# Perceiver block on eight cores: first stage reordered, context tiles 4 and 5 loaded by themselves, tokens loaded from ScalarE's queue

**Profile.** One profiled execution on the slowest core, in us unless ns is written; L12 is line 12 of the kernel. 1 busy time (PEld: TensorE's weight loads), 2 busy tenths in 40 slices (PEclk: granted clock), 3 DMA queues, 4 the chain that ended last, 5 costly groups with the idle time before them and its releaser, 6 DMA issues.

```text
span 145.4 us, 3080 instructions; the slowest of 8 cores (144.3 to 145.4 us)
## 1 busy us (share of the span) xinstructions
PE 139.1 (96%) x1262; PEld 135.9 (93%) x1262; DVE 115.2 (79%) x211; ACT 86.0 (59%) x146; POOL 16.3 (11%) x36
## 2 busy tenths in 40 slices
PE   7999989999999999999999999999999979999991
PEld 7889979999999999999999999999999969986991
DVE  0358065889789999888399999999979949888874
ACT  4086164968488487851476595346395466985700
POOL 4300000000000000031000002079500010220000
PEclk9999999999999999999999999999999999999999
DMA  4699999999300000007999800061433400000001
GB/s 75 191 315 318 305 340 314 345 325 316 131 2 5 0 0 0 5 0 237 239 279 320 365 7 5 0 219 70 137 156 88 203 0 5 0 0 5 0 5 36
DMA packets 4333, 19.47 MB, mean 134 GB/s; under 512 B 480, under 2 KB 992, under 8 KB 2400
## 3 DMA queue, kind: packets, MB, share of 16 engines
q1 hardware_dynamic: 4320, 19.28, 41.3%
HBM read 19.15 MB, written 0.13 MB: 133 GB/s over the span
## 4 chain that ended last, share of the span: by engine, by line
PE 79%; DMA 8%; DVE 5%; SPq 3%; issue 2%; ACT 1%; DVEq 0%
PE ps L458 10%; PE ps L452 10%; PE ps L453 10%; PE ps L418 10%; PE ps L422 9%; PE ps L414 9%; DMA ct_raw<-in_ctx_t 8%; PE ps L340 5%; PE ps L352 3%; PE ps L525 3%; PE ps L489 2%; SPq L276 1%; PE ps L364 1%; PE ps L389 1%; SPq L283 1%
## 5 line engine op out<-in xcount | busy, mean ns | idle before, releaser
L452 PE MATMUL ps<-p_hi,cr_hi 128*128 128x264 f32 x120 | 30.7, 287 | 0.0
L453 PE MATMUL ps<-p_hi,cr_lo 128*128 128x264 f32 x120 | 30.4, 284 | 0.0
L453 PEld LDWEIGHTS ps<-p_hi,cr_lo 128*128 128x128 f32 x120 | 22.7, 189 | 0.0
L452 PEld LDWEIGHTS ps<-p_hi,cr_hi 128*128 128x128 f32 x120 | 22.6, 188 | 0.0
L414 PE MATMUL ps<-qp_hi,ct_hi 128*128 128x264 f32 x128 | 21.3, 287 | 0.3 <-ACT sc L723 0.3
L418 PE MATMUL ps<-qp_hi,ct_lo 128*128 128x264 f32 x128 | 21.0, 285 | 0.3 <-DVE ct_lo L942 0.3
L422 PE MATMUL ps<-qp_lo,ct_hi 128*128 128x264 f32 x128 | 20.8, 284 | 0.0
L458 PE MATMUL ps<-p_lo,cr_hi 128*128 128x264 f32 x120 | 19.5, 285 | 0.0
L723 ACT ACTIVATE sc<-ps 128x264 f32<-128x264 f32 x32 | 12.3, 389 | 11.5 <-PE ps L422 10.6
L418 PEld LDWEIGHTS ps<-qp_hi,ct_lo 128*128 128x128 f32 x128 | 17.7, 188 | 0.5 <-DVE ct_lo L942 0.5
L414 PEld LDWEIGHTS ps<-qp_hi,ct_hi 128*128 128x128 f32 x128 | 17.6, 188 | 0.5 <-ACT sc L723 0.5
(11 more groups left out here) (215 smaller groups left out, 239.5 us busy)
## 6 DMA issues: line engine op xcount, KB each, us to landing
cr_raw<-in_ctx_r SPq DMA_DIRECT2D x4, 1024.0 KB, 24.0
ct_raw<-in_ctx_t SPq DMA_DIRECT2D x3, 1024.0 KB, 14.5
wq_sb<-in_wq SPq DMA_DIRECT2D x4, 256.0 KB, 6.6
wkt_sb<-in_wkt SPq DMA_DIRECT2D x4, 256.0 KB, 9.1
w_q_sb<-in_w_q SPq DMA_DIRECT2D x1, 1024.0 KB, 7.1
w_k_sb<-in_w_k SPq DMA_DIRECT2D x1, 1024.0 KB, 10.7
wv_sb<-in_wv SPq DMA_DIRECT2D x1, 1024.0 KB, 14.0
wo_sb<-in_wo SPq DMA_DIRECT2D x1, 1024.0 KB, 17.3
```

The costliest lines, as they stand in the source:

```text
L452: pe.matmul(o, cr_hi[:, t, d], hi, start=t == 0, stop=False)
L453: pe.matmul(o, cr_lo[:, t, d], hi, start=False, stop=False)
```

**Starting point.**

| | before |
|---|---|
| time, median of 3 runs | 147.15 us (147.11 to 147.37) |
| profiled execution, its own time | 147.26 us |
| span of its slowest core (core 3); all cores | 145.4 us; 144.3 to 145.4 us |
| TensorE matmul busy | 139.1 us, 96% of the span |
| VectorE, ScalarE, GpSimd busy | 79%, 59%, 11% |
| data moved between 7 and 25 us | 286 to 350 GB/s in most slices |
| chain that ended last, by engine | PE 79%, DMA 8% (all of it the load of `ct_raw`), DVE 5%, SyncE's queue 3% |

**Computes.**

```python
# x (2, 128, 512), ctx (2, 2048, 512), 16 heads of 32, fp32
x = x + xattn(layernorm(x), ctx, ctx)     # softmax(q k^T / sqrt(32)) v, with Wq, Wk, Wv, Wo and their biases
x = x + attn(layernorm(x))                # within a token: softmax(q) (softmax(k) v^T), over 16 heads
x = x + ffn(layernorm(x))                 # sigmoid(W_r xr) * (W_v relu(W_k xk)^2), xr and xk mixed with the token before
```

**Patch.** Tokens are issued from ScalarE's queue. The transfer of context tiles 2 and 3 is cut in two, and that of tiles 4 to 7 too. `cen0` is 128 columns wide where it was 96, and so are the query matmuls. The key weights are laid out by head group, and `absorbed` takes one group at a time, each with its own waits. Five warm-up matmuls (each two instructions) stand ahead of the means where there were six, four behind them where there were three, and two behind the variances, while the two ahead of `absorbed` are gone; the variances come ahead of all queries. VectorE makes the `hi` part of context tile 0. The first two logits tiles are interleaved in `first_logits`.

```diff
-WARM_UPS = 6
+WARM_UPS = 5
...
-CT_LOADS = ((0, 1), (1, 2), (2, 4), (4, 8), (8, 12), (12, 16))
-CT_PARTS = ((0, 1), (1, 2), (2, 4), (4, 6), (6, 8), (8, 10), (10, 12), (12, 14), (14, 16))
-CT_AT = (0, 0, 2, 4, 6, 7, 8, 10)
+CT_LOADS = ((0, 1), (1, 2), (2, 3), (3, 4), (4, 6), (6, 8), (8, 12), (12, 16))
+CT_PARTS = ((0, 1), (1, 2), (2, 3), (3, 4), (4, 6), (6, 8), (8, 10), (10, 12), (12, 14), (14, 16))
+CT_AT = (0, 0, 1, 2, 4, 6, 7, 8, 10)
 LATE_QUERIES = 3
...
         wq_sb = place("wq_sb", [P, KT, KT, P])
-        wkt_sb = place("wkt_sb", [P, HALVES, 2, MPH, D // 2])
+        wkt_sb = place("wkt_sb", [P, HALVES, MPH, D])
...
-        cen0 = place("cen0", [P, KT, TP])
+        cen0 = place("cen0", [P, KT, P])
...
-        part_of = {a: i + 1 for i, (a, b) in enumerate(CT_PARTS)}
+        part_of = {a: i for i, (a, b) in enumerate(CT_PARTS)}
...
         def _(sp):
-            sp.dma_start(x_cols[:, :], x).then_inc(S["in_x"], 16)
             def query_weights(m):
...
-            def key_weights(h, part):
-                sp.dma_start(wkt_sb[:, h, part, :, :], wkt[h, part]).then_inc(in_wkt[2 * h + part], 16)
+            def key_weights(h, i):
+                sp.dma_start(wkt_sb[:, h, i, :], wkt[h, i]).then_inc(in_wkt[MPH * h + i], 16)
...
             key_weights(0, 1)
-            for i in range(3):
+            for i in range(4):
                 context_t(i)
...
             query_weights(3)
-            context_t(3)
+            context_t(4)
+            context_t(5)
             key_weights(1, 0)
             key_weights(1, 1)
-            for i in range(4, len(CT_LOADS)):
+            for i in range(6, len(CT_LOADS)):
                 context_t(i)
...
                     pe.wait_ge(S["qp_lo_set"], 2)
-                pe.wait_ge(S["q_set"], (h + 1) * MPH)
-                for kt in range(KT):
-                    if kt % 2 == 0:
-                        pe.wait_ge(in_wkt[2 * h + kt // 2], 16)
-                    for i in range(MPH):
-                        m = h * MPH + i
-                        last = pe.matmul(ps[:, 4 + kt, i * GC:(i + 1) * GC], wkt_sb[:, h, kt // 2, i, kt % 2 * P:kt % 2 * P + P],
+                for i in range(MPH):
+                    m = h * MPH + i
+                    pe.wait_ge(S["q_set"], m + 1)
+                    pe.wait_ge(in_wkt[m], 16)
+                    for kt in range(KT):
+                        last = pe.matmul(ps[:, 4 + kt, i * GC:(i + 1) * GC], wkt_sb[:, h, i, kt * P:kt * P + P],
                                          q_blk[:, m, :, :].rearrange("p j t -> p (j t)"), start=True, stop=True)
...
                 o, c = ps[:, n % 2, 0:HC], slice(h * HC, h * HC + HC)
-                for ins in ((0, 1), (2, 3)) if h == t == 0 else (range(KT),):
-                    if t == 0:
-                        pe.wait_ge(S["qp_hi_set"], 2 * h + (2 if ins[-1] == KT - 1 else 1))
-                    for kt in ins:
-                        pe.matmul(o, ct_hi[:, t, kt, :], qp_hi[:, kt, c], start=kt == 0, stop=False)
-                    if h == 0 and t in part_of:
-                        pe.wait_ge(S["ct_lo_set"], part_of[t])
-                    for kt in ins:
-                        pe.matmul(o, ct_lo[:, t, kt, :], qp_hi[:, kt, c], start=False, stop=False)
+                if t == 0:
+                    pe.wait_ge(S["qp_hi_set"], 2 * h + 2)
+                for kt in range(KT):
+                    pe.matmul(o, ct_hi[:, t, kt, :], qp_hi[:, kt, c], start=kt == 0, stop=False)
+                if h == 0 and t in part_of:
+                    pe.wait_ge(S["ct_lo_set"], part_of[t] + 1)
+                for kt in range(KT):
+                    pe.matmul(o, ct_lo[:, t, kt, :], qp_hi[:, kt, c], start=False, stop=False)
                 for kt in range(KT):
...
                 last.then_inc(S["qk_mm"], 1)
+            def first_logits():
+                def product(t, w, x, ins, first=False):
+                    for kt in ins:
+                        last = pe.matmul(ps[:, t, 0:HC], w[:, t, kt, :], x[:, kt, 0:HC], start=first and kt == 0,
+                                         stop=x is qp_lo and kt == KT - 1)
+                    return last
+                early, late = range(KT // 2), range(KT // 2, KT)
+                pe.wait_ge(S["ct_first_hi"], 1)
+                pe.wait_ge(S["qp_hi_set"], 1)
+                product(0, ct_hi, qp_hi, early, True)
+                pe.wait_ge(S["qp_hi_set"], 2)
+                product(0, ct_hi, qp_hi, late)
+                pe.wait_ge(S["ct_lo_set"], 1)
+                product(0, ct_lo, qp_hi, range(KT))
+                pe.wait_ge(S["ct_hi_set"], 1)
+                product(1, ct_hi, qp_hi, range(KT), True)
+                pe.wait_ge(S["qp_lo_set"], 1)
+                product(0, ct_hi, qp_lo, early)
+                pe.wait_ge(S["qp_lo_set"], 2)
+                product(0, ct_hi, qp_lo, late).then_inc(S["qk_mm"], 1)
+                pe.wait_ge(S["ct_lo_set"], 2)
+                product(1, ct_lo, qp_hi, range(KT))
+                product(1, ct_hi, qp_lo, range(KT)).then_inc(S["qk_mm"], 1)
...
                 for kt in ins:
-                    last = pe.matmul(ps[:, Q_BANKS[m], m * TP:(m + 1) * TP], wq_sb[:, m, kt, :], cen0[:, kt, :],
+                    last = pe.matmul(ps[:, Q_BANKS[m], m * P:(m + 1) * P], wq_sb[:, m, kt, :], cen0[:, kt, :],
                                      start=kt == 0, stop=kt == KT - 1)
...
             feature_means(1, x_t[:, :, :]).then_inc(S["mean_mm"], 1)
-            warm_up(WARM_UPS // 2)
+            warm_up(WARM_UPS - 1)
+            variances(0, 2)
+            warm_up(2)
             pe.wait_ge(S["cen_set"], 1)
             pe.wait_ge(S["zero_set"], 1)
-            queries(0, range(1))
-            variances(0, 2)
-            queries(0, range(1, KT))
-            for m in range(1, MPH):
+            for m in range(MPH):
                 queries(m)
-            warm_up(WARM_UPS // 3)
             absorbed(0)
...
-            for t in range(NKT):
+            first_logits()
+            for t in range(2, NKT):
                 logits(0, t)
...
+            act.dma_start(x_cols[:, :], x).then_inc(S["in_x"], 16)
             act.wait_ge(S["eps_set"], 1)
...
             load_table(ACT.Exp)
-            context_t_high(0)
             absorbed_high(0, 0)
...
             def context_t_low(i):
-                dve.wait_ge(S["ct_hi_set"], i + 1)
+                if i:
+                    dve.wait_ge(S["ct_hi_set"], i)
+                else:
+                    dve.wait_ge(in_ct[0], 16)
+                    dve.tensor_copy(ct_hi[:, 0:1, :, :], ct_raw[:, 0:1, :, :]).then_inc(S["ct_first_hi"], 1)
+                    dve.wait_ge(S["ct_first_hi"], 1)
                 o = slice(*CT_PARTS[i])
...
                 dve.wait_ge(S["q_mm"], m + 1)
-                link(dve.tensor_tensor(q_raw[:, m, :], tokens(Q_BANKS[m])[:, m, :], std0[:, 3, :], ALU.mult))
+                link(dve.tensor_tensor(q_raw[:, m, :], ps[:, Q_BANKS[m], m * P:m * P + TQ], std0[:, 3, :], ALU.mult))
                 dve.wait_ge(S["dve_chain"], head_of_set)
...
-            pool.memset(cen0[:, :, TQ:TP], 0.0).then_inc(S["zero_set"], 1)
+            pool.memset(cen0[:, :, TQ:P], 0.0).then_inc(S["zero_set"], 1)
...
-        "wkt": tiles(a["L0_xattn_Wk"].T).reshape(P, HALVES, MPH, 2, D // 2).transpose(1, 3, 0, 2, 4),
+        "wkt": tiles(a["L0_xattn_Wk"].T).reshape(P, HALVES, MPH, D).transpose(1, 2, 0, 3),
```

More of the change, by code:

```diff
@@ L230, in perceiver @@
             "in_x in_const eps_set avg_set ones_set pad_set dve_chain act_chain mix_set bk_set "
-            "res_set mean_mm cen_set sq_set var_set var_mm std_set q_mm q_set qp_mm qp_hi_set qp_lo_set c_mm "
+            "res_set mean_mm cen_set sq_set var_set var_mm std_set ct_first_hi q_mm q_set qp_mm qp_hi_set qp_lo_set c_mm "
             "c_set ct_hi_set ct_lo_set cr_hi_set cr_lo_set qk_mm s_set top_set tr_mm dg_set bc_mm sub_set p_set "
```

**After the run.** The kernel now needs 1.3% more time.

| | before | after |
|---|---|---|
| time, median of 6 runs each | 147.26 us | 149.16 us (148.48 to 149.49) |
| ratio, after to before | | 1.0128 (95% interval 1.0098 to 1.0159) |
| spans of the cores in the profiled execution | 144.3 to 145.4 us | 145.1 to 147.4 us |
| TensorE matmul busy, slowest core | 139.1 us | 140.3 us |

The change makes the kernel slower by 1.3%, about 1.9 us. (The ratio is taken without disturbed executions, such as one of 161.51 us of the kernel before.)

What follows compares the result with a forecast made beforehand. TensorE, busy 96% of the span, was taken as the bound. Core 3 gains 1.1 + 0.3 = 1.4 us, core 4 only 0.3, both ending near 144.0; the slowest falls 1.3 to 1.4, giving 145.8 us, range 145.2 to 146.6.

Steps and rivals of the forecast that it cites:

- five fillers for six let the means begin some 0.3 us ahead of 3.72: At the start: with five warm-up matmuls for six, the means begin some 0.3 us ahead of 3.72 us.
- the strongest way to the other side: Tokens on ScalarE's queue land later, means slip over a microsecond, tiles 4 and 5 still late: 147.6 us; slower 0.04.
- what is won or lost in the first 22 us reaches the end whole: Behind logits tile 5 TensorE waits for almost nothing until the tail, so savings in the first 22 us reach the end.
- the stall of 1.1 us at logits tile 4: On core 3 tile 5 starts 1.1 us late; with tiles 4 and 5 landing about 1.6 us earlier, that goes.
- 128 columns in place of 96 cost nothing: In the query matmuls: 128 columns cost nothing, as a pass of 132 columns takes the same 0.117 us.
- the second high part of the absorbed queries: It ends at 11.77 us and holds the first logits; claimed to end about 0.3 to 0.5 us earlier.
- the slowest core sets the time: Across cores: core 3 falls from 145.4 to 144.0 us, core 4 from 144.3 to near 144.0; slowest falls 1.3 to 1.4.
- the forecast's own 0.3 us at the start: The gain at the kernel's start, 0.3 us, counted for core 3 and as all that core 4 gains.

**Why the prediction was wrong.**

Forecast were 145.8 us and a gain of 0.9%; measured were 149.16 us and a loss of 1.3% (ratio 1.0128, 1.0098 to 1.0159).

**The main cause is where the tokens are issued.** On ScalarE's queue they are issued at the same moment as the first 256 KB of query weights on SyncE's, and land 3.7 to 4.7 us later; as the first load of SyncE's queue, in the kernel before, they land after 1.9 to 2.5 us. With the tokens alone put back on SyncE's queue the changed kernel took 146.10 us, ratio 0.9988 to the kernel before; with the tokens alone moved in the kernel before, it took 147.92 us, ratio 1.0092. With SyncE's loads held back until the tokens were there, these landed after 1.9 us from ScalarE's queue too.

**The step that failed** is "five fillers for six let the means begin some 0.3 us ahead of 3.72": one warm-up matmul fewer should let TensorE's first work on the tokens, the means, start sooner. It took the landing time of the old queue and looked at the fillers (the warm-up matmuls) alone. The means began 0.8 to 1.7 us later, at 4.5 to 5.45 us. The prediction did name the late tokens as the strongest way to the other side, but gave slower a chance of 0.04, and 147.6 us for it, 1.6 us below what was measured: it priced the slip once, with "over a microsecond", and left out the slow pace that follows TensorE's pause.

**The loss has a second part that the prediction didn't see.** After the pause in which TensorE waits for the tokens it keeps its slow pace for longer on most cores. On the slowest core the first sixteen query passes took 3.02 us, where on core 5 of the same execution they took 1.95. Core 7 had its tokens 0.6 us before core 0, but its passes took 3.06 us against 1.95, and it ended 0.8 us later. With ten fillers ahead of the means instead of five TensorE had no pause, the means began at 4.8 to 5.4 us, no earlier than in the changed kernel, the passes took 1.95 us on all cores, and the kernel took 147.20 us, ratio 1.0043. From 1.0128 to 1.0043 are 0.85%, about 1.2 us: that part is the pace, as little else changed. From there to 0.9988 are 0.55%, about 0.8 us: that is the late start of the means, and in it stands some time in which the longer fill itself ran past the landing of the tokens. The shares are rough: the ratios have intervals of about 0.3% on either side, and the first was taken in other runs than the two others. In the kernel before, with only the tokens moved, three cores whose means began 0.3 to 1.1 us later but whose passes were fast ended at 144.2 to 144.4 us, like the cores of the kernel before. What decides how long the slow pace lasts on a core stays open.

**The other steps, one by one.**

- That what is won or lost in the first 22 us reaches the end whole was right: from the start of tile 5 to the end the cores before and after show the same 123.9 us.
- That the stall of 1.1 us at logits tile 4 would go was right: tile 4 took 1.45 us after, and 1.45 to 1.47 on all eight cores when only the transfer of tiles 4 to 7 was cut in two. Its size for the whole kernel was too big. That cut alone took 146.22 us and was worth 0.3% (0.9938 to 0.9998). In the runs beside it the slowest core of the kernel before stood mostly at 144.6 to 145.1 us, and the kernel took 146.66 us; in the forecast's trace it stood at 145.4, and the kernel took 147.26. Whether the cut would have been worth more there was not measured.
- That 128 columns in place of 96 cost nothing was right: sixteen passes load in 1.87 us in both.
- That the second high part of the absorbed queries, and so the first logits, comes 0.3 to 0.5 us earlier was passed on seven of eight cores once the tokens were on SyncE's queue: it ended 0.3 to 1.2 us earlier, at 10.4 to 11.5 us. The eighth waited for its key weights until 9.2 us and was later than before, at 12.1. Little of this reached the time. In that profile the cores ended at 143.3 to 144.8 us; the slowest was the one with the late key weights, and another waited for context tile 0, which landed at 10.0 us. Against the cut transfer alone (146.22 us) the reordering on top (146.10 us) shows no difference that can be told. So with the tokens in their old place the forecast gain of 0.9% was not there either.
- That the slowest core sets the time was said, and then only cores 3 and 4 were priced. Core 0 of the same trace stood at 144.9 us with no stall, as its tile 4 took 1.45 us (start of tiles 4 and 5):

```profile
19.48 0.55 PEld L414 LDWEIGHTS ps<-qp_hi,ct_hi 128*128 128x128 f32 x4
...
20.93 0.55 PEld L414 LDWEIGHTS ps<-qp_hi,ct_hi 128*128 128x128 f32 x4
```

  It had waited earlier, for tiles 2 and 3, which landed at 12.9 us; the forecast has no term for that, though the change cuts that transfer too. By the forecast's own 0.3 us at the start core 0 would have ended at 144.6, so the slowest core could fall by 0.8 us and not by 1.4.

The Trainium skill, in its page "DMA: Bandwidth & Descriptors", section "Issuing engines are not separate DMA queues", says that loads started by ScalarE, SyncE or GpSimd run on the same 16 DMA engines and interleave. The runs agree: in one microsecond of core 3 after both queues moved packets, 128 and 111 (shown below), and the tokens landed after 1.9 us alone and 3.7 to 4.7 us beside the weights.

**What to carry to other kernels.**

The load that everything waits for goes first in the queue that carries the bulk, and nothing is issued beside it on another queue at the same moment: a second queue saves an issue slot (0.4 us here), but its load shares the DMA engines with the rest, and that cost 0.9% in the one kernel (1.0092) and 1.4% in the other (1.0128 against 0.9988). Before pricing a reordering of work, price the landing of the load at its head. Where TensorE must wait early in a kernel, fill the wait to its latest end rather than its usual one: five more warm-up matmuls gave back 0.85%, though each filler that runs past the landing delays the work itself. And where eight cores each draw their own load delays, a gain seen on one core's trace counts only by what it takes off the slowest in most executions, so price every core.

**What the runs showed of the hardware.**

- A load of 78 KB took 1.9 us to land alone, and 3.7 to 4.7 us when others were issued from another queue at the same time. The lists of the data moved on core 3 after, in the stretches 3 to 4 us and 4 to 5.1 us (queue, packets, MB, share of the 16 engines), show that the tokens' packets were done about a microsecond before the landing was seen, at 5.05 us:

```profile
q1 hardware_dynamic: 128, 0.23, 60.3%
q10 hardware_dynamic: 111, 0.06, 21.2%
...
q1 hardware_dynamic: 164, 0.30, 113.3%
q10 hardware_dynamic: 1, 0.00, 0.1%
```

  q10 is ScalarE's queue, which carries only the tokens here, and only one of its packets starts after 4 us. The last microsecond of the delay is thus not spent on moving the tokens' bytes. With the weights held back the tail was short: on core 3 of that run the stretches 2 to 2.3 us and 2.3 to 2.6 us show

```profile
q10 hardware_dynamic: 82, 0.04, 47.7%
...
q10 hardware_dynamic: 2, 0.00, 0.9%
```

  and the landing was seen at 2.69 us, under 0.4 us after the last packet's start. The Trainium skill ("DMA: Bandwidth & Descriptors", section "Queues, rings and completion order") says that the increment of a semaphore lands only after every earlier write of that DMA engine, across its queues. That would explain why the tail grows with other loads in flight, about 1 us against under 0.4; no run here shows that it is this and nothing else.
- TensorE's pace in the first stage varied between cores and executions. The eight fillers behind the means took 1.92 us on cores 1 and 5 alike after the change, over 0.2 us a pass, and core 5 was at 0.12 us a pass by 7.75 us, while core 1 reached that only during its queries: sixteen passes in 3.02 us are about ten slow ones and six fast ones, which puts the change near 11 us. A longer pause did not mean a longer slow stretch: with only the tokens moved in the kernel before, one core paused for 0.44 us and took 3.14 us for fourteen query passes, another paused for 0.88 us and took 1.70.
```profile
5.40:7.90 2.50, 2.45 (x11) 2.45 (x12) 0.91 (x3) 0.00 (x0) 1.93 (x5) 1.00 0.82 228
9.00:11.80 2.80, 2.80 (x17) 2.80 (x16) 0.91 (x3) 1.58 (x3) 0.00 (x0) 1.00 1.04 296
```

  Later in a core's work the column does fall. In the run with ten fillers core 7 stood still for 1.96 us, waiting for its key weights, and then took 3.71 us for sixteen passes that take 2.07 us elsewhere; the granted clock stands at 0.50, the level of 1.2 GHz, from 12 to 14 us there. The slow passes of the first stage have about the same length (over 0.2 us), so that they too ran at 1.2 GHz is likely; it is read from the passes and not from the clock's column. The Trainium skill ("TensorE: Matmul & The Clock Gate", section "What's actually happening") says that one kernel shows different numbers of slow matmuls from run to run; the eight cores here differ in the same way. The same page, under "Seeing it yourself", says not to trust the clock's events in a trace fully.
